# Cross-attention with routed experts: the keys' remainder, their write-out and the mask move to other places, and the loop over batches turns every seven batches

### What is the reference?

```python
x = x + attention(layernorm(x), ctx, ctx, mask, ...)   # 16 batches of 512 x 512, 16 heads of 32
x = x + ffn(layernorm(x), ...)                         # 8 experts, 1024 hidden, top-k of 1024 tokens each

# attention
qh, kh, vh = split_heads(q @ wq.T + bq), split_heads(k @ wk.T + bk), split_heads(v @ wv.T + bv)
scores = einsum('bhqd,bhkd->bhqk', qh, kh) / sqrt(32)
scores = where(mask == 0, -1e9, scores)                # mask: 16 x 512 integers
out = einsum('bhqk,bhkd->bhqd', softmax(scores), vh) @ wo.T + bo

# ffn
token_idx = top_k((x_flat @ Wg.T).T, 1024); token_w = softmax(top_vals)
h = silu(xg @ W1[e].T) * (xg @ W3[e].T); y = (h @ W2[e].T) * token_w
out.at[token_idx].add(y)
```

### Which lines change?

The remainder of the keys (`k_rest`) is taken by GpSimd between the first and the second sum of the same unit, not in the unit that follows. `spill_k` is issued at the start of a unit on the queue, ahead of the stack. The mask's comparison (`keep_from_mask`) goes from VectorE to GpSimd, and the mask's row (`mask_row`) from VectorE to ScalarE; the mask is loaded in unit 2, not 3. A turn of the loop holds seven batches: two turns in place of fourteen.

```diff
 def over_batches(eng, batches, body):

+    turn = 7
+    assert (batches - 2) % turn == 0
     body(0, True, False)
-    with eng.Fori(1, batches - 1) as b:
-        body(b, False, False)
+    with eng.Fori(0, (batches - 2) // turn) as i:
+        for j in range(turn):
+            body(i * turn + (j + 1), False, False)
     body(batches - 1, False, True)
...
# sync: the queue
+                    if u == 2:
+                        spill_k(NG * b + 3, 3)
+                    if u in (5, 6, 7) and not last:
+                        spill_k(NG * (b + 1) + u - 5, u - 5)
                     if u % 2 == 0 and not (last and u == 6):
                         stack(NG * b + u // 2 + 1, (u // 2 + 1) % NG)
...
                         spill_q(NG * b + 3, 3)
-                        spill_k(NG * b + 3, 3)
-                    if u == 3:
-                        if not last:
-                            load_keep(b + 1)
...
+                    if u in (5, 6, 7) and not last:
+                        spill_q(NG * (b + 1) + u - 5, u - 5)
+                    if u == 2 and not last:
+                        load_keep(b + 1)
                     if u == 6:
                         if not last:
                             stack_row(b + 1, 0)
                         if not first:
                             store_xn(b - 1)
-                    if u in (5, 6, 7) and not last:
-                        spill_q(NG * (b + 1) + u - 5, u - 5)
-                        spill_k(NG * (b + 1) + u - 5, u - 5)
...
# scalar
+            def mask_row(b, par):
+                act.wait_ge(keep_done, b + 1)
+                need(act, sc_exp, 2 * KT * (UNITS * (b - 1) + 6 + 2 * par))
+                nc.scalar.activation(ks[ROWS_MASK:ROWS_MAX, par, 0, :], keep[ROWS_MASK:ROWS_MAX, :], ACT.Identity,
+                                     scale=unmask[ROWS_MASK:ROWS_MAX, :], bias=masked[ROWS_MASK:ROWS_MAX, :]).then_inc(row_done, 1)
...
                     exponentials(unit, 0, 1)
+                    if u == 0:
+                        mask_row(b, 1)
+                    if u == 6 and not last:
+                        mask_row(b + 1, 0)
...
# vector: keep_from_mask, mask_row and their calls go; in read, for keys:
+                    dve.wait_ge(keep_done, b + 2 if t < 3 else b + 1)
...
# gpsimd
+            def keep_from_mask(b):
+                if not (isinstance(b, int) and b == 0):
+                    pool.wait_ge(k_f_done, NG * b)
+                    pool.wait_ge(row_done, 2 * b)
+                pool.wait_ge(keep_in, 16 * (b + 1))
+                pool.sem_inc(mask_seen, 1)
+                nc.gpsimd.tensor_scalar(out=keep[:, :], in0=k_st[:, 0, :].bitcast(I32), scalar1=0.0, scalar2=0.0,
+                                        op0=ALU.is_equal, op1=ALU.is_equal).then_inc(keep_done, 1)
...
-                    if u > 0 and "a" in table[u - 1] and table[u - 1]["a"][0] == "k":
-                        k_rest(group(b, table[u - 1]["a"][1]))
...
+                    if u == 3 and not last:
+                        keep_from_mask(b + 1)
                     add_up(unit, 0)
+                    if "a" in table[u] and table[u]["a"][0] == "k":
+                        k_rest(group(b, table[u]["a"][1]))
```

More of the change, by code:

```diff
@@ L101, in attention @@
         masked = sb("masked", [P, 1])
+        unmask = sb("unmask", [P, 1])
         stats = sb("stats", [P, 2, KT, 6])
@@ L147, in attention @@
         keep_done = sem("keep_done")
+        mask_seen = sem("mask_seen")
+        unmask_done = sem("unmask_done")
         row_done = sem("row_done")
@@ L374, in body @@
                         spill_q(NG * b + 3, 3)
-                        spill_k(NG * b + 3, 3)
-                    if u == 3:
-                        if not last:
-                            load_keep(b + 1)
-                        if not first:
-                            store_x2(b - 1, 0)
-                            store_x2(b - 1, 1)
+                    if u == 3 and not first:
+                        store_x2(b - 1, 0)
+                        store_x2(b - 1, 1)
                     if u == 4 and not first:
@@ L389, in body @@
                             store_xn(b - 1)
-                    if u in (5, 6, 7) and not last:
-                        spill_q(NG * (b + 1) + u - 5, u - 5)
-                        spill_k(NG * (b + 1) + u - 5, u - 5)
-                    if u == 6 and not first:
-                        store_router(b - 1, 0)
+                            store_router(b - 1, 0)
                     if u == 7:
@@ L692, in _ @@
                 normed(0, t)
+            act.wait_ge(pool_init, POOL_INIT)
+            act.wait_ge(stack_init, 2)
+            nc.scalar.activation(unmask[:, :], masked[:, :], ACT.Copy, scale=-1.0).then_inc(unmask_done, 1)
+            act.wait_ge(unmask_done, 1)
+            mask_row(0, 0)
             for n, name in enumerate(WEIGHT_ORDER):
@@ L809, in moments2 @@
                     nc.vector.bn_aggr(out=mv[:, 1, t, :], in_=stats[:, 1, t, :]).then_inc(mv2, 1)
[L811 to L820, removed]
             def maximum(unit, pair):
@@ L854, in _ @@
             moments(0)
-            dve.wait_ge(stack_init, 2)
-            keep_from_mask(0)
-            mask_row(0, 0)
             nc.vector.tensor_copy(bv_cols, b_v[:, :].rearrange("p (c o) -> p c o", o=1).broadcast_to([P, CT, P])).then_inc(bv_done, 1)
@@ L888, in body @@
                         read(b, kind, t, ps_job[1], job_base(b) + n + 1)
-                    if u == 6 and not last:
-                        mask_row(b + 1, 0)
                     if u == 1 and not last:
@@ L895, in body @@
                     fill("as", "lt", "rs")
-                    if u == 0:
-                        mask_row(b, 1)
                     if u == 1 and not last:
@@ L919, in body @@
                         statistics(b + 1, (0, 1))
-                    if u == 3 and not last:
-                        keep_from_mask(b + 1)
             over_batches(dve, B, body)
@@ L988, in _ @@
             inverse_sigma(0, mv1, KT, rstd1, 0)
+            keep_from_mask(0)
             ctx_rest(0, 2)
```

### What did one profiled run look like?

One profiled execution on the slowest core, in us unless ns is written; L12 is line 12 of the kernel. 1 busy time (PEld: TensorE's weight loads), 2 busy tenths in 40 slices (PEclk: granted clock), 3 DMA queues, 4 the chain that ended last, 5 costly groups with the idle time before them and its releaser, 6 DMA issues. The chain is left out here.

```text
span 3225.7 us, 51624 instructions
## 1 busy us (share of the span) xinstructions
PE 2889.9 (90%) x17729; PEld 2198.2 (68%) x17729; DVE 1848.0 (57%) x2294; ACT 1260.0 (39%) x2167; POOL 1500.2 (47%) x978
## 2 busy tenths in 40 slices
PE   5898998999999998999899984179999999999998
PEld 3666766666666666666666652168888888878887
DVE  3666766766776676676676664753443534345331
ACT  2554554554554554454454442012232221223221
POOL 2676776776776676676676664101211111211111
PEclk8899999999999999999999987589999999999999
DMA  4355445454444445435445423013331332323221
GB/s 156 104 148 151 110 146 147 134 140 128 137 138 140 146 129 151 139 114 158 133 120 149 132 80 108 17 53 85 67 96 39 104 76 64 94 52 104 52 59 20
DMA packets 147285, 348.55 MB, mean 108 GB/s; under 512 B 16240, under 2 KB 17520, under 8 KB 140976
## 3 DMA queue, kind: packets, MB, share of 16 engines
q1 hardware_dynamic: 132784, 312.98, 32.6%
q0 software_dynamic: 14336, 33.56, 5.8%
HBM read 227.33 MB, written 117.70 MB: 107 GB/s over the span
## 5 line engine op out<-in xcount | busy, mean ns | idle before, releaser
L824 DVE TENSOR_REDUCE mx<-ps_max 128x2 f32<-128x1024 f32 x512 | 626.4, 1223 | 367.4 <-PE ps_max L489 366.5
L663 ACT ACTIVATE probs<-ps_exp 128x512 f32<-128x512 f32 x1024 | 607.7, 598 | 529.8 <-PE ps_exp L500 479.3
L969 POOL TENSOR_TENSOR psumk<-psumk,probs 128x1024 f32<-128x1024 f32 x256 | 612.7, 2393 | 70.4 <-ACT probs L663 54.2
L1648 POOL DMA_INDIRECT out<-y,idx_out x64 | 102.8, 1606 | 921.1 <-DVE y L1544 737.8
L969 POOL TENSOR_TENSOR psumk<-probs 128x1024 f32<-128x1024 f32 x128 | 303.7, 2373 | 484.3 <-PE ps_av L528 454.5
L500 PEld LDWEIGHTS ps_exp<-qs,ks 100*128 100x128 f32 x2048 | 378.2, 196 | 166.6 <-ACT probs L663 52.5
L500 PE MATMUL ps_exp<-qs,ks 100*128 100x256 f32 x2048 | 445.1, 301 | 42.0 <-ACT probs L663 33.7
L489 PE MATMUL ps_max<-ks,qs 98*128 98x512 f32 x1024 | 346.5, 420 | 65.7 <-DVE mx L824 54.1
L1402 PE MATMUL ps_h<-exT_hi,ew_hi 128*128 128x512 f32 x1024 | 401.9, 392 | 1.5 <-DVE exT_lo L1520 1.5
L1402 PE MATMUL ps_h<-exT_lo,ew_hi 128*128 128x512 f32 x1024 | 399.1, 390 | 0.0
L1402 PE MATMUL ps_h<-exT_hi,ew_lo 128*128 128x512 f32 x1024 | 398.9, 390 | 0.0
(11 more groups left out here) (202 smaller groups left out, 4930.1 us busy)
## 6 DMA issues: line engine op xcount, KB each, us to landing
qs<-q_parts SPq DMA_DIRECT2D x192, 256.0 KB, 4.4
ks<-k_parts SPq DMA_DIRECT2D x192, 256.0 KB, 6.5
w_stage<-in_weights SPq DMA_DIRECT2D x48, 1024.0 KB, 4.7
tok<-in_x SPq DMA_DIRECT2D x32, 1024.0 KB, 5.6
k_parts<-k_st SPq DMA_DIRECT2D x64, 512.0 KB, 3.9
q_parts<-q_st SPq DMA_DIRECT2D x64, 512.0 KB, 4.6
ctx_f<-in_ctx SPq DMA_DIRECT2D x64, 256.0 KB, 6.0
out<-tok SPq DMA_DIRECT2D x64, 256.0 KB, 3.6
```

What stands on the lines that cost most here:

```text
L663: nc.scalar.activation(probs[:, kt, h, :], ps_exp[:, h, :], ACT.Exp, scale=SCALE).then_inc(exp_done, 1)
L824: nc.vector.tensor_reduce(out=mx[:, :, pair], in_=ps_max[:, :, :], axis=AX_X, op=ALU.max).then_inc(max_done, 1)
L969: nc.gpsimd.tensor_tensor(out=psumk[:, :, :], in0=probs[:, 0] if step == 0 else psumk[:, :, :], in1=probs[:, step + 1], op=ALU.add).then_i ...
L1648: pool.indirect_dma_start(out=out, out_offset=bass.IndirectOffsetOnAxis(ap=idx_out[:, i:i + 1], axis=0), in_=y[:, i % HTT, :], in_offset=N ...
```

### How fast was the old version?

| | |
|---|---|
| time, median of 3 runs | 3236.77 us (3231.8 to 3250.08) |
| profiled execution, its own time | 3227.47 us |
| its span | 3225.7 us |
| TensorE busy | 2889.9 us (90%) |
| VectorE busy | 1848.0 us (57%) |
| GpSimd busy | 1500.2 us (47%) |
| ScalarE busy | 1260.0 us (39%) |
| 100 to 1800 us: TensorE, VectorE, ScalarE, GpSimd busy | 1563.16, 1158.93, 876.13, 1177.10 us of 1700 |
| 100 to 1800 us: granted TensorE clock | 0.97 |

### Faster or slower?

The edit saved 2.5% of the run time.

The changed kernel takes 3158.73 us (median, 3155.77 to 3163.3) against 3243.43 us for the kernel before beside it; the ratio is 0.9747, 95% interval 0.9718 to 0.9776. The spans of the profiled executions are 3225.7 us before and 3154.0 us after, 71.7 us apart.

The account below looks back on a forecast made before the run. In the attention half TensorE was taken to set the pace, with its idle time and slow clock to win. Terms of 48, 23 and 15 us sum to 86, taken as 70: 3165 us, 8 in 10 between 3115 and 3215.

Parts of the forecast that it names:

- The keys' write-out: Attention half: an earlier write-out removes TensorE's wait for k_st, 48 us, and the slow matmuls behind it, 23 us.
- Why the write-out came late: GpSimd takes the keys' remainder only in the next unit, at 648.05; the change comes about ten us earlier.
- Twelve turns fewer: At the loop's turn: less TensorE issue and part of the waits behind ScalarE's exponentials, an estimated 15 us won.
- The mask's move: Mask from VectorE (1.56 us a batch) to GpSimd's idle time, two rows to ScalarE: about nothing on the path.
- A discount of 16 us for the next waits: Freed TensorE meets its next waits, on VectorE's maxima and on ScalarE, so 86 us is taken as 70.
- The way to the other side: Seven batches of freshly fetched code stop TensorE every unit: 127 us lost, 3290 us; slower by over 0.5%: 0.09.

### Why was the prediction right in its time and wrong in three of its terms?

The measured time, 3158.7 us, is close to the forecast of 3165 us. The main cause of the gain is the one that was named: the write-out of the projected keys goes out earlier, in one batch 5.5 us after the keys are written and not 12.5, and lands 3.0 us later and not 7.9, so VectorE and TensorE no longer stand waiting for their buffer. In the unit with that wait (unit 6 of a batch's units 0 to 7) the same TensorE instructions took 277.8 us over fifteen batches before and 211.6 us after. With all write-outs back in their old places on the queue, and the rest of the change kept, that unit took 278.6 us and the kernel 3242.3 us, a ratio of 1.0031 to the kernel before. But the gain shows in the time only where the loop's jump back is cheap: with all of the change but a turn of one batch the kernel took 3238.5 us, a ratio of 1.0024; with eight idle instructions of ScalarE ahead of that loop as well, 3153.9 us, a ratio of 0.9767.

- **The keys' write-out, forecast at 71 us (48 of waiting, 23 of slow matmuls): right, 66.2 us.** In that unit TensorE's waits fell by 47.7 us and its busy time by 18.5 us; some 50 us of it ran at the lower of the clock's two levels (granted 0.5, 1.2 GHz) before and none after.
- **Why the write-out came late: misread in part.** The forecast had the transfer held by GpSimd's remainder of the keys at 648.05 us, and expected it ten us earlier. That remainder is the next keys'. For the keys that VectorE waited for it was done at 632.15 us, the write-out was issued at 634.08, and it took 7.9 us to land, with the transfers of the stack and of the mask's row issued just ahead of it. The issue came 7.0 us earlier and the landing 4.9 us quicker. The remainder early with the write-out late won nothing (the 278.6 us above). The write-out first with the remainder late was not tried; as an estimate from these rows it would go out at 632.2 us and land 3.0 us later, at 635.2, ahead of the 636.7 at which VectorE began to wait, but the stack behind it would start 4.6 us later. Whether both moves are needed stays open.
- **Twelve turns fewer, forecast at 15 us: right for the old code, wrong for the new.** The longer turn alone, on the kernel before, took 3216.4 us, ratio 0.9956. In the changed kernel the same twelve turns are worth 80 us. The step that failed is that a turn's price was read from the old trace and carried over. The price hangs on where ScalarE's loop lies in its code: with the change and a turn of one batch, ScalarE stopped 2.8 us (33.1 / 12) behind a jump and then 5.2 us more (61.8 / 12), the second time ahead of all exponentials of the batch. Eight idle copies ahead of that loop took both stops away (3153.9 us); seven of them in the kernel before put its second stop ahead of the exponentials and gave 3286.0 us, ratio 1.0159.
- **The mask's move, forecast at about nothing: wrong, unit 4 of the batch took 20.9 us less.** VectorE's comparison of the mask, 1.56 us, stood ahead of a maximum that TensorE waited for, 16.0 us over fifteen batches; with it on GpSimd these waits are gone. No run moved the mask alone. The other way, its instructions moved ScalarE's loop by seven places, from a turn that cost little to a dear one.
- **A discount of 16 us for the next waits: too small.** ScalarE was named rightly, but 62.1 us were given back in units 2 and 3: the queue stops for the keys' remainder ahead of the context's loads, and ScalarE waits 47.4 us for them in 1400 us, where it waited 8.0 us. With that one write-out behind the loads the wait for the context fell to 11.8 us, but the queue then stood for the mask's load, which goes into the same buffer; TensorE's wait for the maxima's rows was 50.5 us, and the time, 3144.4 us, ratio 0.9734, can't be told from the change's.
- **The way to the other side, code fetched fresh in every unit: it did not happen.** From 300 to 1700 us TensorE had one stop of 1.0 us for issue, and ScalarE one of 2.7 us, at the one jump back.

So the main mechanism was right, and the closeness of the sum is luck: the forecast added 71 + 15 + 0 - 16 = 70 us, and the runs show 66.2 + 43.2 (at the turn) + 20.9 - 62.1 = 68.2 us of the 71.7 us between the spans.

### What carries over to other kernels?

A change of a loop's body or of what stands ahead of it also moves the loop's code, and a jump's price can change by several us with that alone: before a gain or a loss is put down to the work itself, look for stops of "issue" behind the jump, and shift the code by a few idle instructions as a control. A long turn is one cure; a loop that comes to lie elsewhere in its code is another, and here the two were worth the same. On a queue that works in order, a transfer put first brings its own wait with it: read what stands behind it before it is moved. To say what each part of a change is worth, measure between marks of the engine that sets the pace: between VectorE's writes of the keys this change seemed to win 86.2 us, and 66.2 us were left between TensorE's own marks of that unit.

### What was not expected of the hardware?

ScalarE's loop ran without any stop at its jump once it was shifted by eight instructions, and with 65 fewer code packets; unshifted, it stopped 7.9 us a turn ((61.8 + 33.1) / 12). The Trainium skill's rule of two blocks of 256 instructions ("Runtime: NRT & Kernel Launch", "Instruction fetch mechanics") fits it, since the shifted loop, 284 instructions in the built program, would lie in two blocks and the other in three; where the blocks begin is inferred from the stops. The same section says that kernels prefer full unrolling for this: a turn of seven gave a ratio of 0.9747 and the shifted turn of one 0.9767, which are not told apart. The packets of the queue that went from 84 to 19 are smaller than that page's blocks, 0.69 MB / 84 = 8.2 KB.

A wait of TensorE cost more than its length. In unit 6 47.7 us less of waiting took 66.2 us off, 1.4 times; in units 2 and 3 37.0 us more of waiting added 62.1 us, 1.7 times. In the rows shown, waits of 3.24 and 2.50 us are followed by matmuls of 0.63 us in place of 0.40, and the granted clock of 641 to 650 us is 0.81. Not every such wait is: behind one of 3.04 us, up to 409.6 us in the kernel before, the granted clock stays at 1.00.
